# Post-norm layer with a Householder-style recurrence: the chunk recurrence written as a running sum of the state over its decay

## The edit

The recurrence is divided by the running decay. A running sum along each chunk takes the place of the decaying scan; it begins with a column that holds the carried state and that now stands first in A. Its second operand is a constant bf16 mask of ones, zero in the first column. Each chunk loads four tensors (K, A, M, and Z, which now is silu(z) times the running decay) where it loaded six; W, N and the decays are no longer stored. silu(z) is stored in long rows, and loaded again in each value quad by the new `load_z`, to be multiplied by the decay in `values`. M is stored already in the value quad, K, A and Z in the next gate quad; in the gate quad that follows the middle of the quads these stores come two products later. The load of xi for `forget` waits for the store of M (before: of N). A has two buffers, and is loaded two chunks ahead. The stores of the last quad, which were issued as soon as its values were there, come in chunks 1 and 2, and the loads of the ternary weights wait for those of chunk 1. The zeroing of the first state moves from the last quad's first product to `no_state`, behind the first Gram product, which no longer reads it. In `mm_out` the low-half product of the first block comes after the second block's high-half products. The number of matmuls stays the same in every stage.

```diff
...
-    d_z = dram("zs", [NCH, 128, NIC, L], F32)
+    d_z = dram("zs", [NIC, 128, T], F32)
...
-    A = at("A", [128, NIC * LA], F32, 136)
-    W = at("W", [128, NIC * L], F32, 0)
-    NCT = at("NCT", [128, NIC * L], F32, 8)
-    LS = at("LS", [128, NIC * L], F32, 64)
-    Z = at("Z", [128, NIC * L], F32, 72)
...
+    A = [at("A%d" % i, [128, NIC * LA], F32, kb) for i, kb in enumerate((136.0625, 64))]
+    M = at("M", [128, NIC * L], F32, 0)
+    Z = at("Z", [128, NIC * L], F32, 8)
+    MASK = at("MASK", [128, NIC * LA], BF16, 72.0625)
...
-    A3 = A[:, :].rearrange("p (i t) -> p i t", t=LA)
-    STATE = A3[:, :, L]
+    A3 = [a[:, :].rearrange("p (i t) -> p i t", t=LA) for a in A]
+    AU = [a[:, :, 1:LA] for a in A3]
+    STATE = [a[:, :, 0] for a in A3]
...
-            t_zst[ec - NIC] = dma(d_z[:, :, ec - NIC, :].rearrange("c p t -> p c t"),
-                                  ZOUT[:, :].rearrange("p (c t) -> p c t", c=NCH), "sz", w)
+            t_zst[ec - NIC] = dma(d_z[ec - NIC], ZOUT[:, :], "sz", w)
...
-                      (t_gst[p][3], t_xst[j]) + ((t_in_pe,) + t_zfree if qi < 2 else ()))
...
+    def load_z(qi, p):
+        h, jc, _ = QUADS[qi]
+        t_gz[p] = dma(GT[p][0][:, :], d_z[jc + 8 * p][:, h * H:(h + 1) * H], "zn%d" % p,
+                      (toks[p][2], t_zst[jc + 8 * p]))
...
     def forget(qi, p):
...
-        old = tuple(t_gst[p]) + (t_gfree[p],) + ((t_in_pe,) + t_zfree if qi < 2 else ())
+        old = tuple(t_gst[p]) + tuple(t_val[p]) + ((t_in_pe,) + t_zfree if qi < 2 else ())
...
-        l0 = L0[:, jc * NCH + 8 * h:jc * NCH + 8 * h + 8]
-        t_l0 = dve(lambda e: e.tensor_copy(l0, starts(gls)), (t_ls,))
-        t_z = dve(lambda e: e.memset(starts(gls), 0.0), (t_l0, t_n))
+        t_z = dve(lambda e: e.memset(c3(gls)[:, :, 0], 0.0), (t_ls, t_n))
+        t_g0 = dve(lambda e: e.memset(ge[:, :, 0], 0.0), old)
+        t_r0 = dve(lambda e: e.memset(re[:, :, 0], 0.0), old)
         yield
-        t_g0 = dve(lambda e: e.memset(starts(gge), 0.0), (t_ge,))
-        t_r0 = dve(lambda e: e.memset(starts(gre), 0.0), (t_re,))
         t_ge = dve(lambda e: e.tensor_tensor_scan(gge[:, :], gge[:, :], PAT[:, :], 0.0,
-                                                  AL.mult, AL.add), (t_g0, t_pat))
+                                                  AL.mult, AL.add), (t_g0, t_ge, t_pat))
         yield
         t_re = dve(lambda e: e.tensor_tensor_scan(gre[:, :], gre[:, :], PAT[:, :], 0.0,
-                                                  AL.mult, AL.add), (t_r0,))
+                                                  AL.mult, AL.add), (t_r0, t_re))
         yield
         t_p = dve(lambda e: e.tensor_tensor_scan(gps[:, 1:H], gls[:, 0:H - 1], gnc[:, 0:H - 1], 0.0,
-                                                 AL.mult, AL.subtract), (t_z, t_n, t_re))
-        t_p = dve(lambda e: e.memset(starts(gps), 0.0), (t_p,))
-        toks[p] = [t_ge, t_re, t_p, t_z, t_n]
+                                                 AL.mult, AL.subtract), (t_z, t_n, t_ge, t_re))
+        t_p0 = dve(lambda e: e.memset(c3(gps)[:, :, 0], 0.0), (t_p,))
+        t_m = dve(lambda e: e.scalar_tensor_tensor(c3(gnc), c3(gnc), -1.0, re[:, :, 1:LA],
+                                                   AL.mult, AL.mult), (t_p, t_re))
+        pl = PL[:, jc * NCH + 8 * h:jc * NCH + 8 * h + 8]
+        t_pl = dve(lambda e: e.tensor_copy(pl, ge[:, :, L]), (t_ge,))
+        toks[p] = [t_ge, t_re, t_p, t_p0, t_m]
     def values(qi, p):
         h, jc, _ = QUADS[qi]
         j = jc + 8 * p
         gls, gge, gre, gnc, gps, gv = GT[p]
+        ge, re = c3(gge, LA), c3(gre, LA)
         ws = t_dst[qi, p]
...
+        t_g = tt(c3(gls), c3(gls), ge[:, :, 1:LA], AL.mult, (t_ge, t_gz[p]))
         if j == 0:
...
-        t_k = tt(gge[:, :], gv[:, :], gge[:, :], AL.mult, ws + (t_ge,))
+        t_k = tt(ge[:, :, 0:L], c3(gv), ge[:, :, 0:L], AL.mult, ws + (t_ge, t_g, t_pl))
         yield
-        t_a = tt(gre[:, :], gv[:, :], gre[:, :], AL.mult, (t_re,))
-        yield
-        l0 = L0[:, j * NCH + 8 * h:j * NCH + 8 * h + 8]
-        t_w0 = tt(WST[p][:, :], l0, starts(gv), AL.mult, (t_l0,))
-        t_w = tt(gv[:, :], gls[:, :], gv[:, :], AL.mult, (t_z, t_w0, t_a))
-        t_w = dve(lambda e: e.tensor_copy(starts(gv), WST[p][:, :]), (t_w,))
-        t_val[p] = (t_k, t_a, t_w, t_n, t_z)
-    t_val = [None, None]
-    def put_values(qi, p):
+        t_a = tt(c3(gv), c3(gv), re[:, :, 0:L], AL.mult, (t_re, t_k, t_m, t_gfree[p]))
+        t_val[p] = (t_k, t_a, t_m, t_g)
+    def put(names, p, qi):
         h, jc, _ = QUADS[qi]
         cs = slice(8 * h, 8 * h + 8)
         gls, gge, gre, gnc, gps, gv = GT[p]
-        t_gst[p] = [dma(dst[cs, :, jc + 8 * p, :].rearrange("c p t -> p c t"),
-                        buf[:, :].rearrange("p (c t) -> p c t", t=L), sem + str(p), (tok,))
-                    for dst, buf, sem, tok in zip((d_k, d_a, d_w, d_n, d_s),
-                                                  (gge, gre, gv, gnc, gls),
-                                                  ("sk", "sa", "sv", "sn", "sl"), t_val[p])]
+        for n in names:
+            i = "kamg".index(n)
+            src = (c3(gge, LA)[:, :, 0:L], c3(gv), c3(gnc), c3(gls))[i]
+            tok = toks[p][4] if n == "m" else t_val[p][i]
+            t_gst[p][i] = dma((d_k, d_a, d_m, d_g)[i][cs, :, jc + 8 * p, :].rearrange("c p t -> p c t"),
+                              src, "s%s%d" % (n, p), (tok,))
         if jc == 7:
-            t_gall[h] += t_gst[p]
+            t_gall[h] += [t_gst[p]["kamg".index(n)] for n in names]
...
     def load_c(name, c, ws=()):
-        buf, src = {"K": (K, d_k), "A": (A, d_a), "W": (W, d_w), "N": (NCT, d_n),
-                    "S": (LS, d_s), "Z": (Z, d_z)}[name]
-        dst = A3[:, :, 0:L] if name == "A" else v3(buf)
-        t_ld[name, c] = dma(dst, src[c], "c" + name, ws)
+        dst, src = {"K": (v3(K), d_k), "A": (AU[c % 2], d_a), "M": (v3(M), d_m), "Z": (v3(Z), d_g)}[name]
+        t_ld[name, c] = dma(dst, src[c], "c" + name + (str(c % 2) if name == "A" else ""),
+                            ws + (tuple(t_gall[1]) if c == 8 else ()))
...
     def gram(c):
         ps = pb[7]
+        a = A[c % 2]
         for ic in range(NIC):
-            pe(ps[:, 0:LA], K[:, ic * L:(ic + 1) * L], A[:, ic * LA:(ic + 1) * LA], ic == 0, False,
+            pe(ps[:, 0:LA] if c else ps[:, 1:LA], K[:, ic * L:(ic + 1) * L],
+               a[:, ic * LA + (0 if c else 1):(ic + 1) * LA], ic == 0, ic == NIC - 1 and not c,
                (t_ld["K", c], t_ld["A", c], t_state, t_xt.get(c - 1), t_use.get(("e", c - 1)))
                + free[7] if ic == 0 else ())
         qs = QS[c // 8][:, (c % 8) * L:(c % 8 + 1) * L]
-        t_use["A", c] = pe(ps[:, L:LA], qs, ONE[:, :], False, True, (t_qs[c // 8], t_con2), inc=True)
+        t_use["A", c] = pe(ps[:, 0:1], qs, ONE[:, :], not c, True, (t_qs[c // 8], t_con2), inc=True)
         if c + 1 < NCH:
-            ws = (t_use["A", c],) + (tuple(t_gall[1]) if c + 1 == 8 else ())
-            load_c("K", c + 1, ws)
-            load_c("A", c + 1)
+            load_c("K", c + 1, (t_use["A", c],))
...
+    def no_state():
+        nonlocal t_state, t_mask
+        t_state = dve(lambda e: e.memset(STATE[0], 0.0), (t_xcmm[0], t_wcmm[7 * NQ - 7]))
+        t_mask = dve(lambda e: e.memset(MASK[:, :], 1.0), (t_xcmm[2],))
+        t_mask = dve(lambda e: e.memset(MASK[:, :].rearrange("p (i t) -> p i t", t=LA)[:, :, 0], 0.0),
+                     (t_mask,))
     def scan(c):
         nonlocal t_state
+        a, au = A[c % 2], AU[c % 2]
         g = pb[7][:, 384:512].unsqueeze(1).broadcast_to([128, NIC, L])
-        t_e = t_use["e", c] = tt(v3(W), v3(W), g, AL.mult, (t_gam[c], t_ld["W", c]))
-        if c:
-            l0 = L0[:, :].rearrange("p (i c) -> p i c", c=NCH)[:, :, c]
-            t_s = tt(ST1[:, :], l0, STATE, AL.mult, (t_state, t_l0))
-        t_e = t_use["N", c] = tt(W[:, :], W[:, :], NCT[:, :], AL.add, (t_e, t_ld["N", c]))
-        if c:
-            t_e = tt(v3(W)[:, :, 0], v3(W)[:, :, 0], ST1[:, :], AL.subtract, (t_e, t_s))
+        t_e = t_use["e", c] = tt(au, au, g, AL.mult, (t_gam[c], t_ld["A", c], t_use["A", c]))
+        t_e = t_use["M", c] = tt(au, au, v3(M), AL.add, (t_e, t_ld["M", c]))
         t_use["S", c] = dve(lambda e: e.tensor_tensor_scan(
-            W[:, :], LS[:, :], W[:, :], 0.0, AL.mult, AL.subtract), (t_e, t_ld["S", c]))
-        t_state = dve(lambda e: e.tensor_copy(STATE, v3(W)[:, :, L - 1]),
-                      (t_use["S", c], t_use["A", c]))
+            a[:, :], MASK[:, :], a[:, :], 0.0, AL.mult, AL.add), (t_e, t_state, t_mask))
         if c + 1 < NCH:
-            load_c("N", c + 1, (t_use["N", c],))
-            load_c("S", c + 1, (t_use["S", c],))
+            pl = PL[:, :].rearrange("p (i c) -> p i c", c=NCH)[:, :, c]
+            t_state = tt(STATE[(c + 1) % 2], pl, AU[c % 2][:, :, L - 1], AL.mult,
```

(176 more changed lines are left out.)

33 lines of the change are left out of this document (11 added, 22 removed).

## The computation

```python
# per batch element: x [2048, 1024]; inner width 2048, C = 8
xi, z = split(x @ Win.T)                         # 2048 wide each
lam = exp(-C * softplus(omega) * sigmoid(xi @ Wl.T + bl))
v = xi @ Wv.T + bv
h = xi[0]
for t in 1 .. T-1:                               # the recurrence
    Qh = h - 2 * v[t] * (v[t] . h) / (v[t] . v[t])
    h = lam[t] * Qh + (1 - lam[t]) * xi[t]
a = (silu(z) * h_all) @ Wout.T
y = layernorm(x + a)
q = clip(round(y / scale), -127, 127)            # ternary feed-forward layer
out = layernorm(y + (q * scale) @ (tern - 1).T + bias)
```

## Baseline

| quantity | value |
|---|---|
| time, median of 3 runs (all runs) | 2542.9 us (2537.4, 2542.9, 2568.53) |
| the profiled execution: its own time, and the span of its slowest core | 2539.63 us, 2538.1 us |
| spans of the eight cores | 2522.1 to 2538.1 us |
| mean granted TensorE clock of the cores | 0.98 to 0.986 |
| TensorE matmul busy | 2406.7 us (95%) |
| VectorE, ScalarE busy | 1554.2 us (61%), 718.8 us (28%) |
| HBM traffic | 355.62 MB read, 224.40 MB written, mean 229 GB/s |

### Its profile

The page is one execution under the profiler, slowest core; times in us unless marked ns, Lnnn a source line. Parts: engine busy times, 40 slices in busy tenths (PEclk is TensorE's granted clock), DMA queues, the critical chain, the costliest instruction groups (busy, mean ns, idle before and its releaser), DMA issues.

```text
span 2538.1 us, 32871 instructions; the slowest of 8 cores (2522.1 to 2538.1 us)
## 1 busy us (share of the span) xinstructions
PE 2406.7 (95%) x11340; PEld 1438.4 (57%) x11504; DVE 1554.2 (61%) x2039; ACT 718.8 (28%) x1004; POOL 0.2 (0%) x4
## 2 busy tenths in 40 slices
PE   8999998999998999999998999999997889999996
PEld 6887777787873444444443444444444555555652
DVE  6666676656503456665554666545555678888886
ACT  4444444443412132232321232222121112211111
POOL 0000000000000000000000000000000000000000
PEclk9999999999999999999999999999998999999998
DMA  5888888999977777777899786777767975556650
GB/s 183 239 265 254 260 261 247 274 255 259 274 250 235 220 204 219 204 211 217 224 257 314 205 243 200 227 216 229 205 173 264 306 275 214 206 215 219 219 199 33
DMA packets 383300, 582.19 MB, mean 229 GB/s; under 512 B 17312, under 2 KB 271776, under 8 KB 368032
## 3 DMA queue, kind: packets, MB, share of 16 engines
q1 hardware_dynamic: 383136, 580.09, 76.0%
HBM read 355.62 MB, written 224.40 MB: 229 GB/s over the span
## 4 chain that ended last, share of the span: by engine, by line
PE 56%; DVE 15%; DMA 11%; SPq 8%; issue 5%; ACT 5%; DVEq 0%; ACTq 0%
PE pb L179 56%; SPq L197 8%; DVE CO L200 3%; DVE W L200 3%; DVE W L827 3%; DMA xcs<-CO 2%; DVE TS L200 2%; ACT CO L194 2%; DMA GRAW<-w_l 2%; DMA GRAW<-w_v 1%; DVE Z L200 1%; DMA wcs<-CO 1%; ACT GHL L194 1%; DVE GHL L200 1%; DMA GNC<-xfs 1%
## 5 line engine op out<-in xcount | busy, mean ns | idle before, releaser
L179 PE MATMUL pb<-XC,WC 128*128 128x512 bf16 x5267 | 1161.6, 380 | 24.9 <-DMA WC<-wcs 18.8
L179 PEld LDWEIGHTS pb<-XC,WC 128*128 128x128 bf16 x5376 | 526.7, 98 | 656.2 <-issue 28.3
L179 PE MATMUL pb<-WO,GHL 128*128 128x512 bf16 x1488 | 357.7, 381 | 20.2 <-DVE GHL L200 12.5
L179 PE MATMUL pb<-XH,WH 128*128 128x512 f32 x1024 | 282.6, 398 | 35.1 <-ACT WH L194 23.7
L179 PE MATMUL pb<-XL,WH 128*128 128x512 f32 x1024 | 279.2, 395 | 0.0
L179 PE MATMUL pb<-XH,WL 128*128 128x512 f32 x1024 | 276.9, 393 | 0.0
L179 PEld LDWEIGHTS pb<-WO,GHL 128*128 128x128 bf16 x1536 | 149.4, 99 | 168.1 <-issue 27.9
L179 PEld LDWEIGHTS pb<-XH,WH 128*128 128x128 f32 x1024 | 195.6, 192 | 80.6 <-issue 40.3
L179 PEld LDWEIGHTS pb<-XL,WH 128*128 128x128 f32 x1024 | 196.1, 191 | 41.4
L179 PEld LDWEIGHTS pb<-XH,WL 128*128 128x128 f32 x1024 | 194.9, 190 | 41.2
L194 ACT ACT_TABLE_LOAD x67 | 86.0, 1283 | 411.5 <-DVE GPS L524 383.8
(11 more groups left out here) (105 smaller groups left out, 1947.3 us busy)
## 6 DMA issues: line engine op xcount, KB each, us to landing
WC<-wcs SPq DMA_DIRECT2D x224, 512.0 KB, 7.2
wcs<-CO SPq DMA_DIRECT2D x224, 256.0 KB, 6.6
xcs<-CO SPq DMA_DIRECT2D x56, 512.0 KB, 5.2
XC<-xcs SPq DMA_DIRECT2D x28, 1024.0 KB, 16.5
xfs<-XF SPq DMA_DIRECT2D x16, 1024.0 KB, 6.9
GRAW<-w_l SPq DMA_DIRECT2D x32, 512.0 KB, 8.9
GRAW<-w_v SPq DMA_DIRECT2D x32, 512.0 KB, 8.6
zs<-ZOUT SPq DMA_DIRECT2D x16, 1024.0 KB, 14.5
```

Source lines behind the costliest of these rows:

```text
L179: return q.do("tensor", lambda e: e.matmul(out, lhsT, rhs, start=start, stop=stop), waits, inc)
```

## Expected

TensorE was taken to set the time in quads and chunks, so only its pauses could go: 11 + 10 + 4 + 10 + 4 - 6 = 33 us off 2542.9. Predicted 2511 us, range 2494 to 2530.

## On the chip

Faster: a run takes 1.7% less time than it did.

| quantity | before | after |
|---|---|---|
| time, median of the undisturbed runs compared | 2540 us | 2499 us |
| ratio after to before (95% interval) | | 0.9834 (0.981 to 0.9858) |
| the profiled execution: its own time, and its slowest core's span | 2539.63 us, 2538.1 us | 2499.25 us, 2497.7 us |
| spans of the eight cores | 2522.1 to 2538.1 us | 2481.1 to 2497.7 us |
| mean granted TensorE clock of the cores | 0.98 to 0.986 | 0.987 to 0.99 |

The account below looks back on a forecast made before the run.

Parts of the forecast that it names:

- The change-over's transfers: Change-over, pause of 9.9 us behind a late load of W: fewer loads, earlier A and later stores take off 10 us.
- The pause ahead of the first Gram product: Change-over, TensorE's 15.0 us wait for the zeroed state: 11 us go, 4 us left for loads of K and A.
- what is left is the loads of K and A: Before the first Gram product: only these loads, issued 10.5 us ahead, still hold TensorE; 4 us left for them.
- That xi came earlier: Before the first Gram product: xi, waited for 11.1 us, now waits for a store made a quad earlier; within the 11.
- The chunks: Chunk loop, 14 waits for the low halves, 12.5 us in all: low product four matmuls later takes off 10 us.
- fewer VectorE passes do not shorten the stage by themselves: Quads and chunks: TensorE sets the time and the matmul count stays, so only its pauses can go; no size given.
- The middle of the quads: Middle of the quads: stores two products later spare weight loads some of 9.3 us of waits; 4 us off.
- The cost of the late stores: Chunk 1: bias and ternary weights queue behind the late stores; 6 us added.
- The clock: TensorE leaves a change-over pause at a granted clock of 0.52; fewer pauses return about 4 us.

## Looking back

### Why the prediction was right, with its terms mis-sized

The prediction was a gain of 33 us, to 2511 us (its sum gives 2510), from pauses of TensorE that end; measured were a ratio of 0.9834 (0.981 to 0.9858), 2499 us against 2540, and 42.4 us less in the mean span of the cores. The main cause is the one forecast: TensorE does the same work (2406.7 and 2409.5 us busy) and stands still less. In the mean over the cores, 24.0 of the 42.4 us went between the first quad product and the fifth Gram product, most of it where the quads hand over to the chunks, 11.3 in the chunks behind (0.7 us a chunk), and 7.1 ahead of the first quad product. The number came out near for a reason that is in part luck: the parts that the prediction named brought 32.0 us together against its 33, because two came out larger (points 1 and 3) and a cost smaller (6) where two came out smaller (2 and 5); the other 10.4 us, in the first stage and at the first weights of the quads (4), it did not name. Stage times here are from one profiled execution of each kernel. Of its parts:

1. **The change-over's transfers: forecast 10 us, measured 13.6 (9.0 in the interval from the third to the fourth Gram product, 2.7 and 1.9 in its neighbours), and the reason was half wrong.** The prediction named the last stores ahead of the loads, A's early load, and four loads instead of six. With the stores put back at once the changed kernel took as long (ratio 0.9836); with A loaded one chunk ahead besides, as well (0.9817). With two more transfers of 1 MB a chunk that no computation waits for, besides the stores at once, the interval grew from 34.6 to 55.0 us and the kernel lost about half of its gain (0.9924). Moving the loads of the ternary weights down the queue of the old kernel changed only the name of the wait (0.9994). So fewer bytes ended this pause, and not the places in the queue that were tried. The added transfers also write to DRAM what they read, so the size of that pause is not the price of the two loads alone. From about the second Gram product to the fourth, on core 0, the old kernel's queue moved 26.3 MB with the transfer engines busy all the time (100.4%), the changed one 19.5 MB at 81.5%, and with the added transfers 27.9 MB at 100.1%. The Trainium skill, page "DMA: Bandwidth & Descriptors", section Specifications, gives a limit of about 358 GB/s of HBM for each core; the old kernel's 329 GB/s from 2040 to 2050 us lie below it, but the changed kernel moved 408 GB/s from 2003 to 2013 us on core 0, so over 10 us that figure is no ceiling here.

2. **The pause ahead of the first Gram product: forecast 11 us of 15.0, measured about 7 net** (18.9 us to the first Gram product, less 3.3 at the first weights of the quads, less the 8.5 that the next interval grew). TensorE had waited there for VectorE to zero the state, which that product no longer reads. The pause did go: the product waits only 0.2 us for A on core 0. But the transposes behind it also wait for VectorE, which has the decays' scans of the quad before still to do. In the trace of the changed kernel (core 0, the chain: start, length, what):

```profile
1905.15 2.30 DVE GRE L591
...
1907.54 2.30 DVE GPS L594
...
1911.27 1.19 DVE GV L195 x2
...
1913.78 0.07 DVE DVP L776
...
1913.92 0.45 PE pb L178
```

TensorE waits 7.3 us for that L776, and the interval to the second Gram product grew from 33.1 to 41.6 us. The step that failed is "what is left is the loads of K and A": the next consumer of VectorE's list was not looked at. In the old kernel with this part alone, the first Gram product came 9 us sooner and the interval behind it was 5 us longer (mean of cores 4 to 7; ratio 0.9972, 0.9945 to 0.9999). That xi came earlier, which the prediction counted as a reason, was not one: with M stored late, VectorE waited 6.9 us for xi again and the time stayed (0.9842). With the earlier xi it waited for ScalarE at the same operation instead, so it was only 1.5 us better off.

3. **The chunks: forecast 10 us, measured 11.3 (7.9 from the fifth to the sixteenth Gram product, 3.4 behind it), from two sources instead of one.** The low-half product four matmuls later, alone on the old kernel, brought 4.2 and 3.1 us in these stages (ratio 0.9975). The other 3.7 us come with the shorter recurrence. From the start of its first multiplication to the end of its scan, VectorE took 9.64 us before (2103.01 to 2112.65) and 9.32 after (2102.19 to 2111.51): the two small operations on the state between the large ones are gone. That is the 0.3 us by which a chunk fell further, from 33.1 to 32.8 us. On this reading the prediction's sentence that fewer VectorE passes do not shorten the stage by themselves was wrong: with the order alone TensorE still waited 0.3 us a chunk for VectorE at the transposes, so the loop was closed through VectorE, not bound by TensorE's work alone. That the shorter recurrence makes these 3.7 us is argued from this match; it was not tried alone. Other parts are excluded: the stage took 361.5 us with the added transfers, with the last stores at once, with A loaded one chunk ahead and with the short rows of silu(z) alike.

4. **The first stage: not in the forecast, 7.1 us.** silu(z) is stored in rows of 8 KB a partition instead of 512 bytes. With the short rows put back the first quad product started at 744.7 us as before (744.3), not 737.1, and 5 to 8 us of the gain were lost (0.9867). The 7.1 us are on the high side: over five profiled kernels with short rows and five with long ones that start was 744.6 and 739.3 us in the mean, about 5 apart. The stores share the transfer engines with the loads of the next weights, and VectorE waited 41.2 us on one core for those with the short rows, 23.7 with the long ones. The page before showed it: the transfer engines stand at 9 tenths in four slices from 571 to 825 us. The prediction looked only at the change-over. The first weights of the quads, which wait in the same queue, came 3.3 us sooner too, 1.8 of it still with the short rows put back. The Trainium skill, in the same page and section, puts the smallest transfer for full rate at 512 bytes or more; by that row the short rows, of just 512 bytes, should have cost nothing, and here they did: the measurement decides.

5. **The middle of the quads: forecast 4 us, measured about none.** Stores that come two products later were to spare the weight loads there. The waits for weights there were 9.3 us before and 8.8 to 10.8 after (on two cores; the means over the cores are 9.3 and 8.3).

6. **The cost of the late stores: forecast 6 us, measured about 2.** TensorE waits 1.8 to 2.2 us for the ternary weights, and with the stores at once the interval from the third to the fourth Gram product is 34.6 instead of 36.6 us. This part of the change brings nothing; it costs a little there, too little to show in the measured time (0.9836 with the stores at once).

The clock, given 4 us in the forecast, was not measured apart: the mean granted clock of the cores rose from about 0.981 to 0.989, and what that is worth is within the stages above.

### What to carry to other kernels

When a wait names one late load in a full queue, ask first how many bytes go through in that stretch: reordering moved the wait from one tensor to another, and fewer bytes ended it. When a wait at an engine's list is taken away, look at the next operation that waits for the same list; here half of a 15 us pause came back one step behind. And where two engines hand work round a loop, sub-microsecond operations on the closing path count once for each turn, even with TensorE 97% busy; that last point is argued here and was not tried alone.

### What the runs showed of the hardware that was not expected

- A store of 1 MB in rows of 512 bytes landed in 14.1 us (median, core 0), in long rows in 12.4, in a stretch in which the transfer engines were full; the whole stage was about 5 us longer with the short rows (mean of five profiled kernels with each).
- With the transfer engines busy all the time (1973 to 1991 us, 346 GB/s), a single issue on the queue's engine took 17.36 us, and everything listed behind it waited that long.
- A scan of 2064 elements a partition with a bf16 mask as one operand took 4.458 us, one of 2048 with fp32 operands 4.425: 2.16 ns an element both times, so the narrow operand saved nothing.
